# New orders of work on every engine, one block of rows for stacked queries and keys, an earlier load of the second input, and both clearings on ScalarE

### Which function is being tuned?

```python
def ffn(x, wg, W, b):                       # x: 4096 tokens of 128 features, in order
    probs = softmax(xt @ wg)                # 8 experts
    mask = one_hot(argmax(probs), 8)
    locations = cumsum(mask, axis=0) - mask
    mask = mask * (locations < 512)         # tokens over an expert's capacity are dropped
    return gate * (xt @ W[e].T + b[e])      # e: the token's expert; gate: its prob, or 0
def attn(x, w_qkv, w_out, b_out):           # 16 heads of 8 features, blocks of 64
    out_local = softmax over the keys from 32 before to 31 behind each query
    out_global = softmax over every 64th key
    return (out_local + out_global) @ w_out + b_out
x = x + 0.5 * ffn(layernorm(x))
x = x + attn(layernorm(x))
x = x + 0.5 * ffn(layernorm(x))
```

### What was edited?

Rounds up to 1, rounds 2 to 7 and rounds from 8 on now each have their own order of pieces on TensorE, ScalarE, VectorE and GpSimd and their own order of bank claims, all of them new. The pieces themselves are the same. The two heads' rows lie together in rows 40 to 87, and the constants in rows 0 to 39 and 88 to 113, so each half of the stacked keys comes with one DMA in place of two; the bytes are the same. The second sequence's input is now issued ahead of the small weights. ScalarE does both clearings of qx, the second in round 0, and GpSimd's clearing is gone; GpSimd's memset of va1 goes from the start of round 0 to its end.

```diff
-HALF = 64
+ROW0 = 64 - STACK // 2
...
+FIRST_USES = {
+    "T": "a_xt b_nt e_xt g_gate c_ot0 g_loc g_gmt b_lg c_ot1 e_bias c_ot2 a_bias b_pgt c_ot3 b_vg".split(),
+    "Y0": "f_exp2 f_exp3 b_q e_exp0 e_exp1 a_exp0 a_exp1 a_exp2 a_exp3 c_wo0 b_v0 c_wo1 c_wo2 c_wo3".split(),
+    "Y1": "f_exp2 f_exp3 b_k c_bt0 e_exp0 e_exp1 a_exp0 a_exp1 a_exp2 a_exp3 c_bt1 b_v1 c_bt2 c_bt3".split(),
+    "O": "c_o0 c_o1 c_o2 c_o3 b_mt0 b_mt1".split(),
+    "S0": "c_s0 c_s2 c_s4 c_s6 b_s0 b_s2 b_s4 b_s6".split(),
+    "S1": "c_s1 c_s3 c_s5 c_s7 b_s1 b_s3 b_s5 b_s7".split(),
+}
 USES = {
-    "T": "b_nt a_xt e_xt g_gate b_lg g_loc c_ot0 g_gmt a_bias e_bias c_ot1 c_ot2 c_ot3 b_pgt b_vg".split(),
-    "Y0": "b_q f_exp2 b_v0 f_exp3 a_exp0 a_exp1 a_exp2 a_exp3 e_exp0 e_exp1 c_wo0 c_wo1 c_wo2 c_wo3".split(),
-    "Y1": "b_k f_exp2 b_v1 f_exp3 c_bt0 a_exp0 a_exp1 a_exp2 a_exp3 e_exp0 e_exp1 c_bt1 c_bt2 c_bt3".split(),
+    "T": "a_xt b_nt e_xt g_gate c_ot0 g_loc g_gmt a_bias c_ot1 b_lg c_ot2 e_bias c_ot3 b_pgt b_vg".split(),
+    "Y0": "f_exp2 f_exp3 b_q a_exp0 a_exp1 a_exp2 a_exp3 e_exp0 c_wo0 e_exp1 c_wo1 c_wo2 b_v0 c_wo3".split(),
+    "Y1": "f_exp2 f_exp3 b_k c_bt0 a_exp0 a_exp1 a_exp2 a_exp3 e_exp0 c_bt1 c_bt2 e_exp1 c_bt3 b_v1".split(),
     "O": "c_o0 c_o1 c_o2 c_o3 b_mt0 b_mt1".split(),
-    "S0": "c_s0 c_s2 c_s4 b_s0 c_s6 b_s2 b_s4 b_s6".split(),
-    "S1": "c_s1 c_s3 c_s5 b_s1 c_s7 b_s3 b_s5 b_s7".split(),
+    "S0": "c_s0 c_s2 c_s4 c_s6 b_s0 b_s2 b_s4 b_s6".split(),
+    "S1": "c_s1 c_s3 c_s5 c_s7 b_s1 b_s3 b_s5 b_s7".split(),
+}
+LAST_USES = {
+    "T": "a_xt b_nt b_lg a_bias e_xt g_gate c_ot0 g_loc c_ot1 g_gmt e_bias c_ot2 c_ot3 b_vg b_pgt".split(),
+    "Y0": "b_q f_exp2 a_exp0 f_exp3 a_exp1 e_exp0 a_exp2 e_exp1 a_exp3 c_wo0 c_wo1 b_v0 c_wo2 c_wo3".split(),
+    "Y1": "b_k f_exp2 a_exp0 f_exp3 a_exp1 c_bt0 e_exp0 a_exp2 e_exp1 a_exp3 c_bt1 c_bt2 c_bt3 b_v1".split(),
+    "O": "c_o0 c_o1 c_o2 c_o3 b_mt0 b_mt1".split(),
+    "S0": "c_s0 c_s2 b_s0 c_s4 b_s2 c_s6 b_s4 b_s6".split(),
+    "S1": "c_s1 c_s3 b_s1 c_s5 b_s3 c_s7 b_s5 b_s7".split(),
 }
     return 0 <= i - LAG[stage] < (NB + LAG["e"] if stage == "g" else NB)
-PLACES = {n: {(u, i): at for at, (i, u) in enumerate((i, u) for i in ROUNDS for u in uses if active(u[0], i))} for n, uses in USES.items()}
+WHOLE, LATE = 2, 8
+
+
+def uses_of(i):
+
+    return FIRST_USES if i < WHOLE else USES if i < LATE else LAST_USES
+
+
+PLACES = {n: {(u, i): at for at, (i, u) in enumerate((i, u) for i in ROUNDS for u in uses_of(i)[n] if active(u[0], i))} for n in USES}
...
-            def weights():
+            def first_weights():
                 sp.dma_start(cst[:, :], const).then_inc(consts_loaded, 16)
                 sp.dma_start(wg_s[:, :], w_gate).then_inc(gate_loaded, 16)
                 sp.dma_start(we_s[:, :], w_exp).then_inc(experts_loaded, 16)
+
+            def weights():
+
                 sp.wait_ge(zeros_ready, 1)
                 for t in range(TILES):
                     for f in range(2):
                 sp.wait_ge(sems["q_in_dram"], r.nth("q_in_dram", 2 * 16, "b"))
                 sp.nop(nofuse=True)
                 for j in range(2):
-                    sp.dma_start(qx[pb][HALF * j:HALF * j + STACK // 2, :, j, :], q_dram.rearrange("(c j d) t w -> j (d t) c w", c=PAIRS, j=2)[j])\
+                    sp.dma_start(qx[pb][ROW0 + STACK // 2 * j:ROW0 + STACK // 2 * (j + 1), :, j, :], q_dram.rearrange("(c j d) t w -> j (d t) c w", c=PAIRS, j=2)[j])\
                         .then_inc(sems["q_spread"], 16)
                 sp.wait_ge(sems["k_in_dram"], r.nth("k_in_dram", 2 * 16, "b"))
                 sp.nop(nofuse=True)
-                for j in range(2):
-                    sp.dma_start(ks[pb][HALF * j:HALF * j + STACK // 2, :, 0, :],
-                                 k_dram.rearrange("(c j d) t w -> j (d t) c w", c=PAIRS, j=2)[j, :, :, 0:SEQ]).then_inc(sems["k_stacked0"], 16)
-                for j in range(2):
-                    sp.dma_start(ks[pb][HALF * j:HALF * j + STACK // 2, :, 1, :],
-                                 k_dram.rearrange("(c j d) t w -> j (d t) c w", c=PAIRS, j=2)[j, :, :, W:W + SEQ]).then_inc(sems["k_stacked1"], 16)
+                sp.dma_start(ks[pb][ROW0:ROW0 + STACK, :, 0, :], k_dram.rearrange("(c jd) t w -> (jd t) c w", c=PAIRS)[:, :, 0:SEQ])\
+                    .then_inc(sems["k_stacked0"], 16)
+                sp.dma_start(ks[pb][ROW0:ROW0 + STACK, :, 1, :], k_dram.rearrange("(c jd) t w -> (jd t) c w", c=PAIRS)[:, :, W:W + SEQ])\
+                    .then_inc(sems["k_stacked1"], 16)
...
-                for at, of, n in ((STACK // 2, 0, HALF - STACK // 2), (HALF + STACK // 2, HALF - STACK // 2, ROWS - HALF - STACK // 2)):
+                for at, of, n in ((0, 0, ROW0), (ROW0 + STACK, ROW0, ROWS - ROW0 - STACK)):
...
-            rounds(body, {-1: weights, 1: lambda: buffers(0), 2: lambda: buffers(1)})
+            rounds(body, {-1: first_weights, 0: weights, 1: lambda: buffers(0), 2: lambda: buffers(1)})
...
             def second_buffers():
                 pool.wait_ge(sems["xn_ready0"], TILES)
                 nc.gpsimd.memset(va[1][:, :, :, :], 1.0).then_inc(buffers_ready[1], 1)
-                nc.gpsimd.memset(qx[1][0:HALF + STACK // 2, :, :, :].bitcast(F32), 0.0).then_inc(spread_cleared[1], 1)
...
+            def first_passes(r):
                 p, a, b, d, e, f = (s in r.stages for s in "pabdef")
+                if p:
+                    rsqrt(r, 0, "p")
+                if a:
+                    combine(r, 0)
+                    combine(r, 1)
+                    combine(r, 2)
+                    combine(r, 3)
+                if f:
+                    combine_all(r, "f", 2)
+                if b:
+                    add_bias(r)
+                if a:
+                    rsqrt(r, 1, "a")
+                if f:
+                    combine_all(r, "f", 3)
+                if e:
+                    combine_all(r, "e", 0)
+                if a:
+                    hold(r, 1, "a")
+                if e:
+                    combine_all(r, "e", 1)
+                if r.i == 0:
+                    second_buffers()
+                if d:
+                    rsqrt(r, 2, "d")
+
...
+            def body(r):
+                if r.i < WHOLE:
+                    first_passes(r)
+                elif r.i < LATE:
+                    middle_passes(r)
+                else:
+                    last_passes(r)
...
+            def first_passes(r):
                 g, a, b, c, e, f = (s in r.stages for s in "gabcef")
+                if a:
+                    turn(r, 0, "a_xt", "a")
                 if c:
                     logits(r, "c", 0)
                 if b:
                 if c:
                     logits(r, "c", 1)
                     logits(r, "c", 2)
-                if a:
-                    turn(r, 0, "a_xt", "a")
-                if b:
-                    q_k(r)
-                if c:
-                    weigh(r, 0)
                 if f:
                     experts(r, 1, "f", 2)
+                if c:
+                    weigh(r, 0)
+                    weigh(r, 1)
                 if e:
                     turn(r, 2, "e_xt", "e")
-                if c:
-                    weigh(r, 1)
-                if g:
-                    gate(r)
-                if b:
-                    values(r)
-                if c:
-                    logits(r, "c", 3)
-                if b:
-                    global_logits(r)
                 if f:
                     experts(r, 1, "f", 3)
+                if g:
+                    gate(r)
+                if b:
+                    q_k(r)
+                if c:
+                    logits(r, "c", 3)
+                    weighed_turned(r, 0)
...
+            def middle_passes(r):
+                g, a, b, c, e, f = (s in r.stages for s in "gabcef")
+                if c:
+                    logits(r, "c", 0)
+                if a:
+                    turn(r, 0, "a_xt", "a")
+                if c:
+                    logits(r, "c", 1)
+                if f:
+                    experts(r, 1, "f", 2)
+                if b:
+                    turn(r, 1, "b_nt", "b")
+                if c:
+                    weigh(r, 0)
+                    weigh(r, 1)
+                if e:
+                    turn(r, 2, "e_xt", "e")
+                if f:
+                    experts(r, 1, "f", 3)
+                if g:
+                    gate(r)
+                if c:
+                    logits(r, "c", 2)
+                    logits(r, "c", 3)
+                    weighed_turned(r, 0)
+                if b:
+                    q_k(r)
+                if g:
+                    locations(r)
+                if c:
+                    weigh(r, 2)
+                    weigh(r, 3)
+                    out_turned(r, 0)
+                    logits(r, "c", 4)
+                if g:
+                    gates_turned(r)
+                if c:
+                    logits(r, "c", 5)
```

(274 more changed lines are left out.)

476 lines of the change are left out of this document (385 added, 91 removed).

### Where does the old version spend its time?

How to read it: one execution, slowest core, us unless ns; L and a number is a source line. 1 busy time by engine, 2 the same in 40 slices (tenths; PEclk the granted TensorE clock), 3 DMA queues, 4 the chain that set the end, 5 groups by cost and what they waited for, 6 DMA issues and landing times.

```text
span 421.7 us, 11707 instructions
## 1 busy us (share of the span) xinstructions
PE 347.7 (82%) x4419; PEld 236.3 (56%) x4419; DVE 326.1 (77%) x968; ACT 246.4 (58%) x601; POOL 175.9 (42%) x255
## 2 busy tenths in 40 slices
PE   2183785989898998999979997999899998899663
PEld 1122434756775586557755776576756676766320
DVE  3756669588958996899698969897789769965653
ACT  5132531765465848674876677677858586467223
POOL 4534035005211665367345815472457442343215
PEclk9997877799989999999999999999999999999958
DMA  5774440161025002510151005200530052001000
GB/s 160 171 162 97 122 95 2 52 145 29 3 84 137 2 3 69 127 51 3 58 140 53 3 28 144 54 2 3 149 72 2 4 156 66 4 3 29 0 26 26
DMA packets 31252, 26.76 MB, mean 63 GB/s; under 512 B 4316, under 2 KB 28956, under 8 KB 31196
## 3 DMA queue, kind: packets, MB, share of 16 engines
q1 hardware_dynamic: 31196, 26.01, 24.2%
HBM read 17.09 MB, written 8.91 MB: 62 GB/s over the span
## 4 chain that ended last, share of the span: by engine, by line
PE 59%; DVE 20%; ACT 12%; issue 4%; SPq 1%; POOL 1%; DMA 1%; ACTq 0%; POOLq 0%; DVEq 0%
PE bank_S L688 9%; ACT scaled L879 8%; PE bank_Y L622 6%; PE bank_O L707 5%; PE bank_Y L624 5%; PE bank_Y L623 5%; PE bank_T L610 5%; PE bank_T L568 4%; PE bank_T L578 4%; PE bank_Y L631 3%; DVE rmax L1228 3%; PE bank_T L716 2%; PE bank_T L649 2%; PE bank_Y L724 2%; DVE q L1190 2%
## 5 line engine op out<-in xcount | busy, mean ns | idle before, releaser
L879 ACT ACTIVATE scaled<-bank_Y,gms 128x128 f32<-128x128 f32 x336 | 94.2, 396 | 55.7 <-PE bank_Y L624 55.7
L688 PE MATMUL bank_S<-qx,ks 114*128 114x128 f16 (+1 forms) x1024 | 77.6, 224 | 6.1 <-DVE rmax L1228 4.0
L1228 DVE TRANSPOSE_TENSOR_REDUCE rmax<-bank_S 128x32 f32<-128x1024 f32 x64 | 79.2, 1240 | 1.5 <-PE bank_S L688 0.6
L688 PEld LDWEIGHTS bank_S<-qx,ks 114*128 114x128 f16 (+1 forms) x1024 | 65.9, 101 | 18.6 <-DVE rmax L1228 4.9
L894 ACT ACTIVATE pr<-bank_S 128x1024 f32<-128x1024 f32 x64 | 66.0, 1033 | 15.8 <-PE bank_S L688 14.5
L480 POOL TENSOR_TENSOR rstd<-ve,mhalf 128x4 f32<-128x4 f32 x24 | 24.4, 1015 | 80.3 <-DVE ve L1057 80.3
L494 POOL TENSOR_TENSOR twos<-scaled 128x256 f32<-128x256 f32 x32 | 23.8, 745 | 80.7 <-ACT scaled L879 80.6
L622 PE MATMUL bank_Y<-we_hi,xt_lo 128*128 128x512 f16 x128 | 50.7, 396 | 6.3 <-DVE odd L1157 2.7
L623 PE MATMUL bank_Y<-we_hi,xt_hi 128*128 128x512 f16 x128 | 50.5, 395 | 0.0
L624 PE MATMUL bank_Y<-we_lo,xt_hi 128*128 128x512 f16 x128 | 50.4, 394 | 0.0
L510 POOL TENSOR_TENSOR fours<-scaled 128x512 f32<-128x512 f32 x20 | 26.0, 1302 | 36.7 <-ACT scaled L879 36.7
(11 more groups left out here) (117 smaller groups left out, 696.7 us busy)
## 6 DMA issues: line engine op xcount, KB each, us to landing
ks<-k_parts SPq DMA_DIRECT2D x32, 192.0 KB
qx<-q_parts SPq DMA_DIRECT2D x16, 192.0 KB
k_parts<-k SPq DMA_DIRECT2D x8, 288.0 KB, 3.4
x<-in_x SPq DMA_DIRECT2D x8, 256.0 KB, 3.0
q_parts<-q SPq DMA_DIRECT2D x8, 256.0 KB, 3.1
out<-y SPq DMA_DIRECT2D x8, 256.0 KB, 2.4
ks<-in_k_rows SPq DMA_DIRECT2D x2, 640.0 KB
qx<-in_q_rows SPq DMA_DIRECT2D x2, 640.0 KB
```

Of the source, the lines that this page charges most:

```text
L688: last = nc.tensor.matmul(bank[s][:, c * P:(c + 1) * P], ks[pb][0:rows, c, n % 2, (n // 2) * P:(n // 2 + 1) * P], qx[pb][0:rows, c, :, n * ...
L879: last = nc.scalar.activation(scaled[f][:, t % 2, slot, :], bank[n][:, (e - first) * P:(e - first + 1) * P], ACT.Copy, scale=gms[:, t, f, ...
L1228: nc.vector.tensor_reduce(rmax[:, n // 4, :, n % 4, :], bank[s][:, :].rearrange("p (h v q) -> p h v q", v=2, q=32), AX.X, ALU.max, apply_t ...
```

### How long did it take before?

| | before |
| --- | --- |
| time, median of 3 runs | 425.75 us (423.34 to 426.81) |
| time of the profiled execution | 423.45 us, its span 421.7 us |
| busy: TensorE matmul (PE) | 347.7 us, 82% of the span |
| busy: VectorE (DVE) | 326.1 us, 77% |
| busy: ScalarE (ACT) | 246.4 us, 58% |
| busy: GpSimd (POOL) | 175.9 us, 42% |
| chain that ended last, by engine | PE 59%, DVE 20%, ACT 12%, issue 4% |
| mean granted TensorE clock | 0.953 of full speed |

### What was predicted before the run?

The prediction saw a serial chain at the start and, in steady rounds, TensorE busy 36.8 to 37.5 us of 40. Savings of 5 (start) + 2 (round 1) + 3 (new orders) = 10 us gave 416 us, 8 times in 10 between 406 and 423.

### Did it help?

Run time went down by 2.6%.

The change makes the kernel faster: 413.88 us, median of 4 runs (412.38 to 415.74), against 425.35 us before, also the median of 4 (423.34 to 426.81; one more run than in the table above). The ratio is 0.9744, with a 95% interval of 0.9707 to 0.9781; the difference of the medians is 11.5 us. The profiled execution took 412.38 us, the shortest of the four; its span is 410.6 us.

The account below looks back on a forecast made before the run.

Parts of the forecast that it names:

- The start: Serial chain at the kernel's start: earlier input gives 2 us, short cast 4, ScalarE's clearing takes 1 back; minus 5 us.
- The two terms of 2 and 4 us: At the start: about 2 us from lmax no longer waiting for the second input, 4 us from a short cast to hotb.
- The cast held by GpSimd's memset: At the start: the 4.17 us cast to hotb is VectorE held off by GpSimd's clearing of qx; moving it gives 4 us.
- Round 1: TensorE waited 6.3 us for the second layer norm with ready token turns queued behind; putting them first gives minus 2 us.
- The steady rounds: TensorE is busy 36.8 to 37.5 us of 40; of about 18 us left over 240 us, new orders gain 3 us.
- The merged key DMAs: Loads of the stacked keys: they carry the same bytes and are worth nothing by themselves.
- The strongest way to the other side, 431 us: Middle order starts queries and keys later, maxima at round's end; six rounds could lose 2 us each; slower by over 1%: 0.07.
- The serial end: The last expert layer's chain of 30 us is serial and stays.

### Why was the prediction right, and where its terms missed?

The kernel fell from 425.35 to 413.88 us, by 11.5 us. The main cause is that the new order of rounds 2 to 7 keeps those of VectorE's operations that TensorE waits for out of GpSimd's additions. The change without its new orders took the kernel to a ratio of 0.9887, the whole change to 0.9744; with the old order put back in rounds 2 to 7 alone it stood at 0.992. Rounds 4 to 7 took 175.08 us in the old order and 170.73 in the new one. Cutting GpSimd's additions of one stage to a few columns shortened them by 7.9 us in the old order (to 167.14) and by 0.1 us in the new one (to 170.59). So the new order saves 7.8 us of meetings in these four rounds and gives 3.5 us of it back. The other part of the gain, 4 to 5 us, is made at the start, where the second sequence's input comes earlier and GpSimd's clearing no longer holds VectorE.

Point by point:

- **The start, forecast at minus 5 us.** Right in mechanism and nearly in size. The gates of round 0 were evacuated at 16.60 us instead of 21.01, 4.4 us earlier: lmax, the first step of the routing, came 1.89 us sooner, the cast to hotb behind it took 0.18 us instead of 4.17, and ScalarE's clearing took 0.8 us back. At the end of round 1 all of the change but the orders was 3.55 us ahead, and by the ratio of its whole time 4.8 us. The two terms of 2 and 4 us do not add up, however: the early input alone brought the gates to 16.81 us, since GpSimd's memset moved ahead with it, and moving the clearing alone brought them to 17.37 us (with the second input landing 1.1 us sooner by chance).
- **The cast held by GpSimd's memset.** Right. With the clearing moved alone the cast took 0.73 us, and ended with the 1.06 us memset that remained.
- **Round 1, forecast at minus 2 us by putting ready work ahead of a wait for the layer norm.** The gain was there when it was made and did not last by itself. With the new first order, and the old one from round 2, round 1 ended 2.24 us earlier than with the old orders throughout, but at the end of round 3 it was 0.6 us behind (156.00 against 155.40 us). TensorE's wait of 6.3 us for the layer norm, from which the term was read, stayed at 5.9 us; only the work behind it was pulled ahead. That the 2 us last to the end of the kernel is not shown.
- **The steady rounds, forecast at minus 3 us.** The size was near, the cause was missing. The prediction took the 3 us in 40 in which TensorE is idle as a stock to draw on, and named no wait that the new orders would shorten. The measured gain is 4.35 us in rounds 4 to 7 (175.08 to 170.73) and 3.8 us from round 2 to 7, and the gain in rounds 4 to 7 came from VectorE: in round 5 it is busy 36.01 us instead of 38.14 with the same 109 instructions. In the kernel before, q, k and kge (the lower parts of queries and keys, and a product of the keys) and gm_all (the gates) took 1.51, 1.21, 0.62 and 1.30 us where they met GpSimd's additions, and 0.69, 0.68, 0.37 and 0.22 us in the kernel after, and TensorE waited 1.4 us for kge behind them in every steady round. The rows for this were there to be asked: one operation with very different durations. The prediction had seen the same hold at the start, on the cast, and had not looked for it in the rounds.
- **The merged key DMAs, forecast as worth nothing.** Right with the old orders: 175.08 us for rounds 4 to 7 with them, 174.87 before. Under the new order, where the chain that ended last goes through the load of the stacked keys, it was not tried.
- **The strongest way to the other side, 431 us: the middle order starts queries and keys later, and six rounds lose 2 us each.** Right as a mechanism, too large, and outweighed. The subtraction q starts 10.95 us behind the end of the round before (in round 5), where it was 6.21, and TensorE now waits 11.2 us in the span for the stacked keys, 8 times, at most 2.1 us. With the meetings out of the way in both, the new order is 3.5 us longer than the old one in rounds 4 to 7, 0.9 us in each.
- **The serial end stays.** Right: from the last nmax of round 8 to the end it is 52.5 us after and 52.8 before.

The terms summed to 10 us and the time fell by 11.5. Some luck is in that: the start gave the 4 to 5 us of the forecast, and the orders together 6 to 7 us against 2 + 3, but no more than 4.35 us of it has a shown cause. The other 2 to 3 us lie ahead of round 4 and behind round 7, and what made them stays open: ahead of round 4, two executions of the same instructions differ by 3.7 us.

By the Trainium skill's page "SBUF — State Buffer", section "Who interferes with whom", VectorE and GpSimd share one pair of SBUF ports: a cast or tensor_scalar that uses both ports, and an operation with two SBUF inputs if GpSimd reads, block against GpSimd, and the later one waits for the whole instruction of the other. This case's traces agree. With the clearing moved alone, the cast was held by a memset until its end (14.54 against 14.51 us). With the early input alone, hot, an operation with two SBUF inputs, took its 0.19 us in the midst of a 3.51 us memset, which only writes. In the kernel before, q, with two SBUF inputs, took 1.51 us against an addition that reads; and in the kernel after a tensor_scalar took 1.21 us against such an addition, as the last section shows.

### What carries over to other kernels?

Before reordering a pipelined kernel, look for operations of VectorE whose duration differs between places for the same shape, and see what GpSimd ran at that moment; the excess counts where TensorE waits for that result, or where the chain that ended last goes through it. To price such meetings, shrink GpSimd's operands and leave order and waits alone, and do the same in the other kernel as a control; the pair also tells what the new order costs apart from the meetings (3.5 us here). A load that is needed early belongs ahead of loads that are needed late, and an initialisation on GpSimd away from the serial chain at the start.

### What did the runs show of the hardware?

The hold works in both directions. While q ran in the kernel before, GpSimd's twos took 1.06 us; in the next such sum of that round, with no meeting, it takes 0.72 us. The new order isn't free of it either. The timeline of the kernel after:

```profile
241.89 1.26 POOL L534 TENSOR_TENSOR fours<-scaled 128x512 f32<-128x512 f32 x1 [2.36 <-ACT scaled L1188]
241.98 1.21 DVE L1519 TENSOR_SCALAR ve<-mv 128x4 f32<-128x4 f32 x1
243.10 0.68 DVE L1547 TENSOR_TENSOR xt_lo<-xt,xt_hi 128x512 f16<-128x512 f32 x1
```

The operation ve, on 4 elements for each partition, took 1.21 us, against 0.17 elsewhere, and ended at 243.19, just behind the addition (243.15). Here it costs the rounds next to nothing: with light additions VectorE spent 1.89 us instead of 5.01 on all of ve in rounds 4 to 7, and they took 170.59 instead of 170.73 us.

The same instructions up to round 3 ended at 152.84 us in one execution and at 156.55 in another. The granted TensorE clock differs there: from 30 to 40 us 0.68 and 0.56, from 40 to 50 us 0.50 and 0.67, from 50 to 62 us 0.83 and 0.79, from 62 to 72 us 1.00 and 0.84. The low values begin in both where TensorE had waited 5.9 us for the layer norm, up to 34.6 and 34.0 us. How much of the 3.7 us the clock explains was not tried, and neither was why rounds 2 and 3 took 2.8 us more with the old order behind the new first one; between the two executions of the same instructions they differ by 2.0 us.
